# A conditioned adapter and a transformer block on one core: another order of the work in the first attention period

### What does this kernel compute?

```python
# x (8, 256, 256), h (8, 64), all float32
Wd_b = Wd + ((h @ Wdd.T + bdd) * 0.1).reshape(B, 128, 256)
Wu_b = Wu + ((h @ Wdu.T + bdu) * 0.1).reshape(B, 256, 128)
x = x + einsum('bln,bdn->bld', relu(einsum('bld,bnd->bln', x, Wd_b) + bd), Wu_b) + bu
cond = silu(silu(h @ W_t1.T + b_t1) @ W_t2.T + b_t2 + c) @ W_c.T + b_c
g1, b1, g2, b2, a1, a2 = split(cond, 6)
qkv = (layernorm(x) * g1 + b1) @ W_qkv.T + b_qkv      # 16 heads of 16
o = softmax(q k^T / 4) v
x = x + (o @ W_o.T + b_o) * a1
x = x + (gelu_tanh((layernorm(x) * g2 + b2) @ W_f1.T + b_f1) @ W_f2.T + b_f2) * a2
```

### What does the change do?

In the first period four heads (`score_pair` 0 and 2) are scored before anything else, the fourth head in bank 4. h1 of batch 7 is transposed into the bank VAL in one piece; VectorE scales it to the whole, and ScalarE copies the high part from there (after head 7, not after head 3). k of batch 6 is projected whole into bank 5 right behind that transposition, before the first row maxima, and VectorE takes its low part before them. The values of heads 0 to 3 come at n = 4, of 4 to 7 at n = 8, of 8 to 11 at n = 12, and the `max_pair` of heads 12 and 13 comes before the last values. v of batch 6 is projected at n = 6 and 10. At the period's end k of batch 7 goes to VAL, the attention's output projection starts with the terms of the high part, and v of batch 7 is projected whole there, so that no half of it is left for period 1; four idle matmuls stand in period 1 in its place. In period 1 the first row maxima of batch 2 come before the transposition of h2, and VectorE takes two of them before it scales h2. Two of the four pieces of the copy of W_f2's high part move from ScalarE's first period to its second.

```diff
--- before.py
+++ after.py
@@ -239,7 +239,7 @@
 
             if i == B - 1:
                 return LAST_BANKS[n % 5]
-            if i < 2 or n < 3:
+            if i == 1 or n < 3:
                 return S_BANKS[n % 3]
             return M_BANKS[1] if n == 3 else S_BANKS[(n - 1) % 3]
 
@@ -411,6 +411,8 @@
 
             def h1T_low(b):
                 pool.wait_ge(h1T_f_ready, b + 1)
+                if b == B - 1:
+                    pool.wait_ge(h1T_hi, B)
                 low(h1T[b % 2][1][:, :, :], h1T_f[:, :, :], h1T[b % 2][0][:, :, :]).then_inc(h1T_lo, 1)
 
             def h2T_low(a):
@@ -595,7 +597,7 @@
                     act.activation(h2T[0][:, :, :], h2T_f[:, :, :], ACT.Copy).then_inc(h2T_hi, 1)
                     return
                 act.wait_ge(h2tr_done, a + 1)
-                high_of(h2T[0], banks, a, M_G2, M_B2, 3 if a == 0 else 4).then_inc(h2T_hi, 1)
+                high_of(h2T[0], banks, a, M_G2, M_B2, 2 if a == 0 else 3).then_inc(h2T_hi, 1)
 
             def table(func):
                 act.activation(scrap[:, 1:2], scrap[:, 0:1], func)
@@ -694,26 +696,29 @@
                     if n == 11:
                         copy_o(i, 0)
                     if i == 0 and n == 3:
-                        act.wait_ge(h1tr_done, B)
+                        k_high(B - 2, M_BANKS[2])
+                    if i == 0 and n == 7:
+                        act.wait_ge(h1T_f_ready, B)
                         act.wait_ge(v_done, B - 2)
-                        high_of(h1T[1][0], (B_H1, B_DN), B - 1, M_G1, M_B1, 2).then_inc(h1T_hi, 1)
-                    if i == 0 and n == 5:
-                        k_high(B - 2, ACC)
-                    if i == 0 and n >= 9 and n % 2 == 1:
-                        weights_high(wf2, wf2_f, ld_wf2, (n - 9) // 2, 4)
-                    if i == 0 and n == 13:
+                        act.activation(h1T[1][0][:, :, :], h1T_f[:, :, :], ACT.Copy).then_inc(h1T_hi, 1)
+                    if i == 0 and n in (11, 15):
+                        weights_high(wf2, wf2_f, ld_wf2, n // 4 - 2, 4)
+                    if i == 1 and n in (1, 3):
+                        weights_high(wf2, wf2_f, ld_wf2, 2 + n // 2, 4)
+                    if i == 0 and n == 12:
                         copy_v(B - 2, ACC)
-                    if i == 1 and n == 3:
+                    if i == 1 and n == 1:
                         copy_v(B - 1, ACC)
+                if i >= 1:
+                    table(ACT.Gelu_apprx_tanh)
                 copy_o(i, 1)
                 c = i - 1
                 if i == 0:
                     copy_negmax(1)
                     oT_high(0)
                     q_high(B - 1, ACC)
-                    k_high(B - 1, M_BANKS[1])
+                    k_high(B - 1, VAL)
                 else:
-                    table(ACT.Gelu_apprx_tanh)
                     if i + 1 < B:
                         copy_negmax(i + 1)
                     if i == 1:
@@ -825,7 +830,7 @@
                                                  mod[:, M_B2 + f, a:a + 1], ALU.mult, ALU.add)
                     last.then_inc(h2T_f_ready, 1)
                     return
-                whole_of(h2T_f, banks, a, M_G2, M_B2, 3 if a == 0 else 4).then_inc(h2T_f_ready, 1)
+                whole_of(h2T_f, banks, a, M_G2, M_B2, 2 if a == 0 else 3).then_inc(h2T_f_ready, 1)
 
             def row_max(b, n, banks=None):
                 g, e, r = place(n)
@@ -953,19 +958,19 @@
             q_high_low(B - 2, ACC)
             dve.wait_ge(h1tr_done, B)
             dve.wait_ge(h1T_lo, B - 1)
-            whole_of(h1T_f, (B_H1, B_DN), B - 1, M_G1, M_B1, 2).then_inc(h1T_f_ready, 1)
+            for f in range(KT):
+                last = dve.tensor_scalar(h1T_f[:, f, :], PS[:, VAL, f * P:(f + 1) * P], mod[:, M_G1 + f, B - 1:B],
+                                         mod[:, M_B1 + f, B - 1:B], ALU.mult, ALU.add)
+            last.then_inc(h1T_f_ready, 1)
+            k_low(B - 2, M_BANKS[2])
 
             for i in range(B):
                 c = i - 1
-                if i == 1:
-                    h2T_whole(0)
                 for n in range(NH):
                     if i + 1 < B:
                         row_max(i + 1, n)
-                    if i >= 2 and n == 1:
+                    if i >= 1 and n == 1:
                         h2T_whole(i - 1)
-                    if i == 0 and n == 3:
-                        k_low(B - 2, ACC)
                     if n == 7 and i >= 2:
                         mlp_scaled(i - 2)
                 o_divided(i)
@@ -974,7 +979,7 @@
                     q_low(B - 1, ACC)
                     residual(0)
                     stats(0, X[:, 0], x2_ready, bn2, bns2_ready, mv2, st2_ready, ve2, ve2_ready)
-                    k_low(B - 1, M_BANKS[1])
+                    k_low(B - 1, VAL)
                 else:
                     if i + 1 < B:
                         gelu_cut(c, 0)
@@ -1063,7 +1068,7 @@
                 if b == B - 1:
                     pe.wait_ge(h1T_f_ready, b)
                     pe.wait_ge(relu_ready, B)
-                    transpose_apart((B_H1, B_DN), h1[1]).then_inc(h1tr_done, 1)
+                    transpose4(bank(VAL), h1[1]).then_inc(h1tr_done, 1)
                     return
                 pe.wait_ge(h1T_f_ready, b)
                 transpose4(bank(B_H1), h1[b % 2]).then_inc(h1tr_done, 1)
@@ -1165,11 +1170,11 @@
                 if b >= 3 and n == 2:
 
                     pe.wait_ge(exp_done, NH * (b - 1) + 4)
+                if n == 0 and b == 1:
+
+                    pe.wait_ge(exp_done, 4)
                 if n == 2 and b == 1:
-                    pe.wait_ge(h1T_hi, B)
-                    pe.wait_ge(h1T_f_ready, B)
-                if n == 0 and b == 2:
-                    pe.wait_ge(k_lo, B)
+                    pe.wait_ge(k_lo, B - 1)
                 if n == 2 and b == 2:
                     pe.wait_ge(h2T_hi, b - 1)
                     pe.wait_ge(h2T_f_ready, b - 1)
@@ -1195,12 +1200,13 @@
                     pe.matmul(PS[:, at_, 0:P], wqkv[0][:, 0, 0:128], wqkv[0][:, 0, 0:P], start=True, stop=True)
 
             def score_pair(i, n):
-                if i >= 2 and n == 2:
-                    pe.wait_ge(gelu_done, 4 * (i - 1))
+                if i != 1 and n == 2:
+                    if i >= 2:
+                        pe.wait_ge(gelu_done, 4 * (i - 1))
                 elif i == B - 1:
                     if n >= 4:
                         pe.wait_ge(exp_done, NH * i + n - 3)
-                elif i >= 2 and n == 4:
+                elif i != 1 and n == 4:
                     pe.wait_ge(exp_done, NH * i + 2)
                 elif n >= 2:
                     pe.wait_ge(exp_done, NH * i + n - 1)
@@ -1280,18 +1285,17 @@
             def project_o(i):
                 pe.wait_ge(oT_hi, i + 1)
                 pe.wait_ge(oT_lo, i + 1)
-                if i == 0:
-                    pe.wait_ge(w_lo, 1)
                 for t in range(TT):
                     c = slice(t * 128, (t + 1) * 128)
                     m = three(PS[:, S_BANKS[0], t * D:(t + 1) * D],
                               [(pair(oT, full, k, c), pair(wo, full, k, full)) for k in range(KT)])
                 m.then_inc(wo_done, 1)
 
-            def project_o_last():
-
-                i = B - 1
+            def project_o_high_first(i):
+
                 pe.wait_ge(oT_hi, i + 1)
+                if i == 0:
+                    pe.wait_ge(w_lo, 1)
                 for t in range(TT):
                     for k in range(KT):
                         for w in range(2):
@@ -1306,6 +1310,8 @@
 
             def h2_transpose(a):
                 pe.wait_ge(h2_ready, a + 1)
+                if a == 0:
+                    pe.wait_ge(k_lo, B)
                 if a == B - 1:
                     transpose_apart((VAL, S_BANKS[2]), h2).then_inc(h2tr_done, 1)
                 else:
@@ -1494,42 +1500,49 @@
                 if i == B - 1:
                     last_heads()
                 for n in range(0, NH if more else 0, RT):
-                    if i < 2 or n != 2:
+                    if i == 1 or n != 2:
                         score_pair(i, n)
+                    if i != 1 and n == 0:
+                        score_pair(i, 2)
                     if i >= 2 and n == 0:
-                        score_pair(i, 2)
-                        if more:
-                            max_pair(i + 1, 0)
+                        max_pair(i + 1, 0)
+                    if i == 1 and n == 4:
+                        max_pair(i + 1, 0)
                     if i == 1 and n in (2, 4):
                         keep_busy(M_BANKS[2], 6)
                     if i == 1 and n == 4:
                         h2_transpose(a)
-                    if i == 1 and n == 6:
                         pe.wait_ge(v_ready, B)
                         keep_busy(ACC, 8)
-                    if i < 2 and n >= LAG:
+                    if i == 0 and n >= LAG:
                         max_pair(i + 1, n - LAG)
```

(34 more changed lines are left out.)

### Where does the old version spend its time?

One profiled execution on the slowest core, in us unless ns is written; L12 is line 12 of the kernel. 1 busy time (PEld: TensorE's weight loads), 2 busy tenths in 40 slices (PEclk: granted clock), 3 DMA queues, 4 the chain that ended last, 5 costly groups with the idle time before them and its releaser, 6 DMA issues.

```text
span 322.8 us, 6672 instructions
## 1 busy us (share of the span) xinstructions
PE 300.2 (93%) x2644; PEld 236.1 (73%) x2644; DVE 205.2 (64%) x420; ACT 204.0 (63%) x410; POOL 109.5 (34%) x100
## 2 busy tenths in 40 slices
PE   0599789999999899999999999999999999999995
PEld 0132228978889668769779878978978968978995
DVE  0022217766998876786985986885795796631852
ACT  0322104567676883769769778877876966986570
POOL 5000625565353460670251232233143134053220
PEclk9979999999999999999999999999999999999999
DMA  7999999958965325423025025014204302001010
GB/s 282 422 423 421 419 398 399 412 220 280 362 246 197 133 84 177 201 81 119 2 71 193 0 67 175 26 57 134 75 18 151 97 2 67 2 3 66 2 35 33
DMA packets 17743, 52.89 MB, mean 164 GB/s; under 512 B 2080, under 2 KB 4768, under 8 KB 14256
## 3 DMA queue, kind: packets, MB, share of 16 engines
q1 hardware_dynamic: 17712, 52.46, 44.5%
HBM read 41.82 MB, written 10.50 MB: 162 GB/s over the span
## 4 chain that ended last, share of the span: by engine, by line
PE 79%; DMA 11%; DVE 3%; ACT 3%; issue 2%; SPq 1%; POOL 1%; DVEq 0%; POOLq 0%; ACTq 0%
PE PS L1015 41%; PE PS L1231 9%; PE PS L1211 7%; DMA ring<-wdelta_in 6%; PE PS L1180 6%; PE PS L1379 3%; DMA wqkv_f<-wqkv_in 3%; PE PS L1048 3%; PE PS L1270 2%; DMA base<-base_in 2%; PE PS L1041 1%; PE PS L1030 1%; PE PS L1195 1%; DVE negmax L833 1%; PE PS L1189 1%
## 5 line engine op out<-in xcount | busy, mean ns | idle before, releaser
L833 DVE TENSOR_REDUCE negmax<-PS 128x2 f32<-128x512 f32 x128 | 81.9, 686 | 13.1 <-PE PS L1180 12.5
L690 ACT ACTIVATE probs<-PS 128x512 f32<-128x512 f32 x128 | 68.6, 601 | 28.0 <-PE PS L1211 27.9
L398 POOL TENSOR_TENSOR rs<-ve,neghalf 128x2 f32<-128x2 f32 x16 | 13.8, 863 | 89.5 <-DVE ve L758 87.7
L1015 PE MATMUL PS<-wf_hi,g_hi 128*128 128x256 f32 x128 | 38.2, 299 | 0.3 <-DVE g_lo L744 0.3
L1015 PE MATMUL PS<-h2T_hi,wf_hi 128*128 128x256 f32 x124 | 37.7, 304 | 0.0
L1379 PE MATMUL PS<-ring,hbd 128*32 128x512 f32 x128 | 26.5, 698 | 11.1 <-DMA base<-base_in 10.2
L1015 PE MATMUL PS<-wf_lo,g_hi 128*128 128x256 f32 x128 | 36.2, 283 | 0.0
L1015 PE MATMUL PS<-wf_hi,g_lo 128*128 128x256 f32 x128 | 36.1, 282 | 0.0
L1015 PE MATMUL PS<-h2T_lo,wf_hi 128*128 128x256 f32 x124 | 35.0, 282 | 0.0
L1015 PE MATMUL PS<-h2T_hi,wf_lo 128*128 128x256 f32 x124 | 35.0, 282 | 0.0
L1231 PE MATMUL PS<-probs,v_all 128*32 128x256 f32 x512 | 33.0, 384 | 0.0
(11 more groups left out here) (148 smaller groups left out, 677.0 us busy)
## 6 DMA issues: line engine op xcount, KB each, us to landing
ring<-wdelta_in SPq DMA_DIRECT2D x15, 1024.0 KB, 17.5
qk_scr<-qk_parts SPq DMA_DIRECT2D x7, 1024.0 KB, 6.2
q_stack<-qk_scr SPq DMA_DIRECT2D x24, 256.0 KB, 3.2
k_stack<-qk_scr SPq DMA_DIRECT2D x24, 256.0 KB, 3.5
wf_f<-wf_in SPq DMA_DIRECT2D x2, 1024.0 KB, 12.9
a<-a_scr SPq DMA_DIRECT2D x8, 256.0 KB, 3.3
out<-X SPq DMA_DIRECT2D x7, 256.0 KB, 2.6
ring<-wdelta_in SPq DMA_DIRECT2D x2, 512.0 KB, 20.0
```

What stands on the lines that cost most here:

```text
L398: pool.tensor_tensor(rs[:, :], ve[:, :], neghalf[:, :], ALU.pow).then_inc(rs_ready, 1)
L690: act.activation(probs[s % 2][:, j].rearrange("p t q -> p (t q)"), bank(s_bank(i, n)), ACT.Exp, scale=DH ** -0.5).then_inc(exp_done, 1)
L833: dve.tensor_reduce(negmax[:, :, r * NE * G + e * G + g], bank2(banks[n % len(banks)] if banks else max_bank(b, n)), AX.X, ALU.max, negate ...
L1015: m = pe.matmul(out_, lhs[a], rhs[c], start=first and i == 0 and a == c == 0, stop=last and i == n - 1 and a == 1, **kw)
```

### How long did it take before?

| | before |
|---|---|
| time of a call, median of 3 (lowest to highest) | 324.48 us (324.34 to 324.57) |
| profiled execution's own time | 324.58 us |
| its span | 322.8 us |
| TensorE busy in the span | 300.2 us, 93% |
| VectorE busy | 205.2 us, 64% |
| ScalarE busy | 204.0 us, 63% |
| GpSimd busy | 109.5 us, 34% |
| TensorE in the chain that ended last | 79% |
| mean granted TensorE clock | 0.995 of full |

### Did it help?

About level: a run takes 0.26% more time than it did.

| | before | after |
|---|---|---|
| time of a call, median of 20 (lowest to highest) | 324.51 us (324.31 to 325.61) | 325.35 us (325.07 to 326.39) |
| ratio after to before, 95% interval | | 1.0026 (1.0020 to 1.0031) |
| span of the profiled execution | 322.8 us | 323.5 us |
| first scores of period 0 / of period 1 | 104.88 / 128.30 us | 104.78 / 127.44 us |
| reciprocal at the end of period 1 / of period 6 | 146.37 / 273.22 us | 146.49 / 273.94 us |

The account below looks back on a forecast made before the run. TensorE, busy for 93% of the span, was taken to bound the kernel; 324.48 - 0.8 (first period) - 0.45 (output projection) + 0.4 (v of batch 7) - 0.3 (period 1) = 323.3 us, between 322.2 and 324.5.

Parts of the forecast that it names:

- what the first two periods save reaches the end whole: Behind period 1 TensorE has almost no idle time, so savings in the first two periods shorten the whole call equally.
- 0.8 us of the 1.24 us of TensorE's idle time: First period: four heads scored ahead and values a block sooner return 0.8 us of TensorE's 1.24 us idle time.
- row maxima starting about 0.7 us later: First period: k of batch 6, cut first, delays VectorE's row maxima about 0.7 us, so not all idle time returns.
- 0.45 us come back at the output projection: End of the first period: starting the output projection with the high part removes its wait, returning 0.45 us.
- six more matmuls ahead of period 1 cost 0.9 us: Other half of v of batch 7, moved ahead of the second period: costs 0.9 us there, about 0.4 us net.
- 0.3 us are gained in period 1: Period 1: row maxima before h2T and one pair computed before the last values save 0.3 us, estimated.
- The way to the other side: Second period: TensorE waits for ScalarE's added copies, period 0 for VectorE's later start; 325.2 us; chance of slower 0.10.

### Why was the prediction wrong?

The main cause: two side steps of the change, each of which takes nothing away, cost more than the rebuilt first period gave. In period 1 the row-maxima scores of heads 12 and 13 follow those of heads 10 and 11 without the values of heads 8 to 11 between them, so TensorE idles 0.79 us for VectorE; with that step alone in the kernel before, period 1 grew from 18.07 to 18.76 us and the kernel was 1.0026 times as long (1.0011 to 1.0041). And ScalarE's table switch stands ahead of the last copy of o_aug, which delays every period from 2 to 6 by 0.12 us, 0.60 us in all; with that step alone in the kernel before, the ratio was 1.0018 (1.0009 to 1.0027). With both steps undone in the changed kernel the ratio was 0.9986 (0.9978 to 0.9994) in place of 1.0026. The forecast was 323.3 us; 325.35 us were measured.

The change without these two steps gave less than forecast too: with both undone the kernel was 0.45 us faster than before, where 1.15 us were expected of the whole. The first period did become 0.76 us shorter (23.42 to 22.66 us), but 0.49 us of that is ScalarE's work on two copies of weights, moved into the second period, where it costs 0.51 us.

- That what the first two periods save reaches the end whole: this step failed, as it took the later periods as unchanged and left them out of the sum. The diff moves one line of ScalarE's, the table switch, for every period from 1 on, and the prediction did not price it. The price can be read ahead of time in the kernel before: the gap between the last exponential and the copy of o_aug is 1.28 us, and from the start of the load to the first instruction behind the dummy activation it is 1.40 us (170.57 to 171.97 us). Period 1 shows the other side: its gap was 1.61 us, the switch fits, and with the switch alone moved, period 1 took 18.06 us against 18.07 us.
- For this load the Trainium skill, in "ScalarE: Activation LUTs", section "What ACT_TABLE_LOAD costs", gives about 1283 ns, and about 1380 ns for a drain with it. The trace agrees on the load, 1.28 us. It shows no drain of that size here: the load begins 0.01 us after the exponentials end and the next activation 1.30 us after the load's start. The measurement decides. By the 2.66 us that the Trainium skill gives there for a switch, an estimate, the copy would have come more than another microsecond later in each period.
- That 0.8 us of the 1.24 us of TensorE's idle time in the first period come back, with row maxima starting about 0.7 us later: the row maxima did start 0.68 us later, counted from the first scores, but the gain failed, in size and in path. TensorE's idle time from the first scores to the transposition of o_aug rose from 1.24 to 1.41 us. That stretch is 0.58 us shorter (15.79 to 15.21 us), yet with the two weight copies back in the first period, and both side steps undone, it took 15.69 us: the new order gives 0.10 us. The prediction counted TensorE's idle time, while the stretch ends with ScalarE: TensorE's last values start 0.05 to 0.08 us behind ScalarE's last exponentials in the kernel before, in the changed one and in the one with the copies back. Counted from the first scores these exponentials end after 13.95 us before, 13.84 us with the new order and all copies, and 13.34 us with two copies moved away.
- That 0.45 us come back at the output projection, while six more matmuls ahead of period 1 cost 0.9 us: better than forecast. From the transposition of o_aug to the scores of period 1 it took 7.45 us with all twelve matmuls of v of batch 7 in it, against 7.63 us with six. The bracket of 0.45 us understated that gap: matmuls begin every 0.12 us but are drawn 0.28 us long, and from the last start of k (125.03 us) to the first of the projection (125.76 us) it was 0.73 us. And the six matmuls cost 0.51 us there: from the first of v to the next scores it was 1.03 us before (127.27 to 128.30 us) and is 1.54 us now (125.90 to 127.44 us).
- That 0.3 us are gained in period 1, by earlier row maxima and by one pair ahead of the last values: this step failed, and had the wrong sign. The row maxima did begin 1.61 us earlier, counted from the period's first scores (4.02 against 5.63 us), but TensorE was busy for 21.68 of the 21.70 us from 128.30 us on in the kernel before, so it had no wait for them to lose. The pair moved ahead cost 0.69 us, as the kernel with it put back (18.36 against 19.05 us) and the kernel with it alone both measured.
- The way to the other side, that ScalarE's second period gets more copies ahead of its exponentials, TensorE waits for them and the idle time is only moved: it happened, as a wait of 0.64 us for the third pair of scores. With the two weight copies put back, period 1 fell by 0.51 us and the first period rose by 0.49 us. Moving them is thus neutral for the kernel: it explains the small gain, and not the slowdown. The 325.2 us named for that way came near the measured time by luck, since it has neither of the two side steps in it.

### What carries over to other kernels?

Work that fits a gap "about" is to be measured against it: a fixed task of 1.42 us put into a gap of 1.28 us costs the difference in every period, and where the next use was hidden already it brings nothing. Two steps of one ring of banks, read by another engine, want other work between them; moving the second forward by one place moved the wait, here 0.79 us, from under that work onto the bare engine. Idle time of the busiest engine is not what a new order can return: where another engine's last result ends the stretch, as ScalarE's exponentials did here, look at what stands in that engine's queue. And read the diff for lines that act in every period, however small: here 0.12 us, five times, weighed more than all that the rest of the change gained (0.45 us).

### What did the runs show that was not expected?

The parts added up almost exactly by stages: period 1 of the changed kernel took 18.36 us with heads 12 and 13 put back, whatever the table switch did, and over all eight kernels a steady period took 25.37 to 25.39 us or 25.49 to 25.51 us, by the place of the table switch alone. Against that, the start of the first scores wandered between kernels whose code ahead of it is the same: 104.88 us in the kernel before, and 105.56 us in it with the table switch alone moved, which is a line of period 1 and later. These 0.68 us are nearly as much as the whole effect. Lengths between landmarks inside the traces, and ratios over many runs, could tell the causes apart; single spans could not have.
